# Masked decays on GpSimd: a product with a 0/1 matrix in place of an affine select, in an SSD layer on eight cores

## The chip, the cores and the metric

The kernel runs on the 8 cores of one Trainium2 chip. Each core takes one image of the batch of 8, and the cores exchange nothing. The metric is the device time in microseconds (us) of the slowest core; lower is better. Engines are named as the profile names them: PE is TensorE (PEld its weight load), DVE VectorE, ACT ScalarE, POOL GpSimd, SP SyncE.

## What is computed

The reference normalises an image of 64 x 64 positions and 384 channels by groups, runs a state-space layer over its 4096 positions, adds the result to the image, and runs a second layer of window sums. What the change touches is the decay matrix of the state-space layer:

```
def segsum(x):
    ...
    x_segsum = jnp.cumsum(xe, axis=-2)
    mask_incl = jnp.tril(jnp.ones((T, T), bool), 0)
    return jnp.where(mask_incl, x_segsum, -jnp.inf)
...
A_cumsum = jnp.cumsum(A, axis=-1)
L = jnp.exp(segsum(A))
Y_diag = jnp.einsum('bclhn,bcshn,bhcls,bcshp->bclhp', Cm, Bm, L, X)
```

For each of 12 heads, the decay from position s to position l is the exponential of the sum of A over the positions after s up to l. The kernel gets these sums by a matrix product: a matrix that holds A of position k in row k and column l where k is at most l, and 0 elsewhere, is multiplied by a constant matrix of ones and zeros.

## The kernel before, in words

A core's 4096 positions are cut into 8 tiles of 512 positions, and each tile into 4 pieces of 128 positions; here such a piece is called a slot (`walk_scan`, slots i = 0 to 3 of tile t). Every engine walks the 32 slots in the same order, with its own list of instructions, and the lists are tied together by semaphores. Nothing is scheduled by a program: the order on each engine is the order in which the code is written.

In a slot, PE transposes the positions' channels, computes the decay sums of three groups of four heads, computes projections of the current and of later tiles between them, and then sums the output. The three groups of heads are j = 0, 1, 2, and their decay sums go as follows.

- POOL fills the matrix `a_tri` of one group with the masked values of A: two instructions of 128x512 elements, one for a high part `a_hi` and one for a low part `a_lo` (`mask_decays`, L446 to L453). `a_tri` has two buffers, which alternate by group, so group n waits until PE has used group n - 2 (`decay_summed`).
- PE multiplies them (L753) into the PSUM ring, two matmuls of 512 columns for a group. For j = 2 it first runs an input projection (L541, or L558 in slot 2), then waits for ACT to have read the first group's sums and for POOL's second instruction (`a_tri_ready`).
- ACT takes the exponential into `mix`. DVE multiplies `mix` by `bc_m` (L1338), and PE uses the product in the output sums (L711).

In its list for a slot, POOL first makes `a_tri` of this slot's j = 2, then the inverse root of the variance of the slot before (`ln_root`, L422 and L424), then `a_tri` of j = 0 and 1 of the next slot, in slots 1 and 3 the low part `xz_lo` of an input (L437), and last the gate's product of the slot before (L432). So j = 2 of a slot is asked for and used in the same slot, and j = 0 and 1 are made nearly a slot ahead.

DVE's list for a slot: row statistics of the output, `bc_m`, `bc_scaled` and `x_dt` from PSUM (L1322, L1323, L1326), the three products with `mix` (L1338), the state's update (L1349, L1353), and between them the taps of the next tile's convolution, 48 of L1164 and 9 of L1193 and L1196 in each tile but the last. A tap is a scalar_tensor_tensor that reads two operands in SBUF. PE transposes `bc_scaled` (L761) after the three decay sums of a slot, once `x_dt` is written.

Of the kernel before, what the change touches and what calls it, by code (L numbers as in the profile page):

```python
# [29 lines left out]
ALU = mybir.AluOpType  # L30
# [3 lines left out]
P = 128  # L34
# [14 lines left out]
HG = 4  # L49
# [75 lines left out]
def build(nc, A):  # L125
    with ExitStack() as ctx:
        def sb(name, *shape, dtype=F32):
            return ctx.enter_context(nc.sbuf_tensor(name, list(shape), dtype))

        def sem(name):  # L130
            return ctx.enter_context(nc.semaphore(name))
# [22 lines left out]
        upto = sb("upto", P, P)  # L154
# [39 lines left out]
        a_tri = sb("a_tri", P, 2, 2, HG * P, dtype=F32R)  # L194
# [129 lines left out]
        a_tri_ready = sem("a_tri_ready")  # L324
# [76 lines left out]
        def _(e):  # L401
# [44 lines left out]
            def mask_decays(n):  # L446

                e.wait_ge(decay_summed, START + n - 1)
                for part, src in enumerate((a_hi[:].bitcast(F32), a_lo[:])):
                    a = src[:, n * HG:(n + 1) * HG]  # L450
                    e.affine_select(a_tri[:, n % 2, part].rearrange("p (h l) -> p h l", h=HG),  # L451
                                    a.unsqueeze(2).to_broadcast([P, HG, P]), pattern=[[0, HG], [1, P]], base=0,
                                    channel_multiplier=-1, compare_op=ALU.is_ge, fill=0.0).then_inc(a_tri_ready, 1)  # L453


            acc = conv_out[:, 0, FIRST_POOL]
# [7 lines left out]
            for j in range(2):  # L464
                mask_decays(j)

            def slot(t, u, i, first=False, top=False, left=0):
                s = t * SUBS + i
                mask_decays(s * NG + 2)
                if not first:  # L470
                    ln_root(s - 1)
                if s + 1 < NSUB:
                    for j in range(2):
                        mask_decays((s + 1) * NG + j)
                if i % 2 == 1 and s + 1 < NSUB:
                    xz_low((s + 1) // 2)
                if not first:
                    gate_rows(s - 1, t if i else t - 1, (i - 1) % SUBS)
# [1004 lines left out]
```

## Time and profile before

| | us |
|---|---|
| median of 3 runs | 906.0 (904.47 to 906.15) |
| the profiled execution's own time | 905.44 |
| its span, from the first to the last instruction of its slowest core (core 4) | 903.6 |
| spans of the eight cores | 900.1 to 903.6 |
| PE busy (share of the span) | 825.6 (91%) |
| DVE busy | 718.4 (80%) |
| ACT busy | 555.7 (62%) |
| POOL busy | 384.2 (43%) |

Busy time is the time in which an engine had an instruction under way, waits for a port within the instruction included. The share is an average over stages: a first stage of loading and normalising (to about 100 us), the 32 slots (about 102 to 740 us), and the second layer. The 32 slots are where the changed instructions stand. PE's ends are modelled, and spans on POOL are rough.

### The profile page before, as it was taken

The page shows a single profiled execution, that of the slowest core. Times are in us where ns is not written, and L with a number is a line of the kernel's source. Part 1 is how long each engine was busy: PE and PEld are TensorE (multiplying, and loading weights), DVE is VectorE, ACT ScalarE, POOL GpSimd, SP SyncE. Part 2 cuts the span into 40 slices and gives each one's busy share as a digit, 9 for nine tenths or more (in the row PEclk, how much of TensorE's full clock was granted, in tenths as well). Part 3 has the DMA queues.
Part 4 walks back from the last instruction along what each step waited for, and adds up shares of the span by engine and source line. Part 5 has one row for each costly group of instructions (what it writes and reads, how often), then busy time and mean ns, then how long its engine had stood idle before and what let it go on. Part 6 is the DMA issues. An engine that isn't in the chain of part 4 may idle for free.

```text
span 903.6 us, 15169 instructions; the slowest of 8 cores (900.1 to 903.6 us)
## 1 busy us (share of the span) xinstructions
PE 825.6 (91%) x5726; PEld 703.5 (78%) x5726; DVE 718.4 (80%) x1118; ACT 555.7 (62%) x1086; POOL 384.2 (43%) x389
## 2 busy tenths in 40 slices
PE   0599699999999999999999999999998998699996
PEld 0255477888888888888888888888877877599995
DVE  5789489888989898988989898989885431389896
ACT  0362667657766768576677667685665552288885
POOL 2216534344445434544444454345434411055655
PEclk9999699999999999999999999999999998699998
DMA  8600000000000000000000000000000000011111
GB/s 274 205 1 1 0 2 1 1 19 1 18 18 1 19 1 18 2 18 1 18 1 18 18 1 19 1 19 1 19 1 18 18 2 22 17 45 62 54 54 70
DMA packets 17623, 24.42 MB, mean 27 GB/s; under 512 B 2800, under 2 KB 14096, under 8 KB 17168
## 3 DMA queue, kind: packets, MB, share of 16 engines
q1 hardware_dynamic: 17552, 23.46, 8.0%
q8 instruction: 46, 0.75, 0.4%
q14 instruction: 25, 0.20, 0.1%
HBM read 17.16 MB, written 6.29 MB: 26 GB/s over the span
## 4 chain that ended last, share of the span: by engine, by line
PE 67%; DVE 19%; ACT 4%; issue 4%; POOL 2%; DMA 2%; SPq 1%; DVEq 0%; POOLq 0%; ACTq 0%
PE proj L595 10%; PE proj L541 8%; PE proj L582 8%; DVE conv_out L1164 8%; PE y_sums L711 7%; PE turned L832 5%; PE y_sums L699 3%; PE y_sums L704 3%; PE ring L753 3%; PE ring L842 3%; PE y_sums L842 2%; DVE bc_acc L1196 2%; PE proj L528 2%; DMA xb<-in_x 2%; PE turned L604 2%
## 5 line engine op out<-in xcount | busy, mean ns | idle before, releaser
L1164 DVE SCALAR_TENSOR_TENSOR conv_out<-conv_in,w_conv,conv_out 128x512 f32<-128x512 f32 x336 | 287.9, 920 | 0.0
L451 POOL TENSOR_SCALAR_AFFINE_SELECT a_tri<-a_hi 128x512 fp32r<-128x512 f32 x96 | 76.0, 792 | 169.7 <-PE ring L753 169.7
L432 POOL TENSOR_TENSOR gate<-gate,y_affine 128x768 f32<-128x768 f32 x32 | 78.4, 2450 | 121.2 <-ACT y_affine L872 121.2
L595 PE MATMUL proj<-gate,w_out 128*128 128x256 f32 x540 | 127.2, 386 | 0.0
L595 PEld LDWEIGHTS proj<-gate,w_out 128*128 128x128 f32 x540 | 101.4, 192 | 13.4
L711 PEld LDWEIGHTS y_sums<-x_dt,mix 128*128 128x128 f32 x768 | 97.7, 191 | 14.1 <-DVE mix L1338 5.7
L711 PE MATMUL y_sums<-x_dt,mix 128*128 128x64 f32 x768 | 96.6, 269 | 2.0 <-DVE mix L1338 2.0
L872 ACT ACT_TABLE_LOAD x66 | 84.7, 1283 | 2.5 <-PEq L1475 1.3
L1349 DVE TENSOR_TENSOR gained<-ring,pair_mask 96x256 f32<-96x256 f32 x32 | 13.4, 418 | 89.1 <-PE ring L791 89.1
L872 ACT ACTIVATE gate<-proj 128x512 f32<-128x512 f32 x48 | 28.4, 592 | 86.1 <-PE proj L582 86.1
L451 POOL TENSOR_SCALAR_AFFINE_SELECT a_tri<-a_lo 128x512 fp32r<-128x512 f32 x96 | 80.3, 836 | 0.0
L872 ACT ACTIVATE mix<-ring 128x512 f32<-128x512 f32 x96 | 53.7, 592 | 31.7 <-PE ring L753 31.7
L872 ACT ACTIVATE y_affine<-turned,chan 128x128 f32<-128x128 f32 x192 | 70.2, 463 | 1.0 <-PE turned L604 1.0
L1338 DVE TENSOR_TENSOR mix<-mix,bc_m 128x512 f32<-128x512 f32 x96 | 65.7, 735 | 5.1 <-ACT mix L872 5.0
L753 PE MATMUL ring<-a_tri,after_r 128*128 128x512 f32 x192 | 59.3, 418 | 8.4 <-ACT mix L872 5.5
L437 POOL TENSOR_TENSOR xz_lo<-xb,xz_hi 128x768 fp32r<-128x768 f32 x15 | 32.8, 2184 | 79.5 <-ACT xz_hi L872 79.5
L872 ACT ACTIVATE cs<-ring 96x256 f32<-96x256 f32 x32 | 12.2, 381 | 71.3 <-PE ring L761 71.3
L582 PE MATMUL proj<-xz_hi,w_z_hi 128*128 128x256 f32 x288 | 54.1, 296 | 0.0
L832 PE MATMUL turned<-xres,conv_out 128*128 128x128 f32 x384 | 50.2, 282 | 0.4 <-ACT conv_out L872 0.4
L872 ACT ACTIVATE conv_out<-proj 128x384 f32<-128x384 f32 x86 | 36.3, 493 | 22.2 <-PE proj L823 22.2
L582 PE MATMUL proj<-xz_hi,w_z_lo 128*128 128x256 f32 x288 | 49.7, 281 | 0.0
L582 PE MATMUL proj<-xz_lo,w_z_hi 128*128 128x256 f32 x288 | 49.6, 280 | 0.0
(175 smaller groups left out, 1844.7 us busy)
## 6 DMA issues: line engine op xcount, KB each, us to landing
xb<-in_x SPq DMA_DIRECT2D x8, 768.0 KB, 12.3
xres<-in_x SPq DMA_DIRECT2D x16, 384.0 KB, 3.5
out<-gate SPq DMA_DIRECT2D x32, 192.0 KB, 1.9
gate<-in_w_xbc SPq DMA_DIRECT2D x1, 1152.0 KB, 10.1
conv_out<-in_w_z SPq DMA_DIRECT2D x1, 1152.0 KB, 8.5
w_out<-in_w_out SPq DMA_DIRECT2D x1, 1152.0 KB, 12.3
xres<-in_band_c SPq DMA_DIRECT2D x1, 220.5 KB, 2.9
mix<-in_to_group SPq DMA_DIRECT2D x2, 48.0 KB, 8.1
```

The source lines that it names most:

```text
L432: e.tensor_tensor(v, v, y_affine[:], ALU.mult).then_inc(rows_gated, 1)
L451: e.affine_select(a_tri[:, n % 2, part].rearrange("p (h l) -> p h l", h=HG), a.unsqueeze(2).to_broadcast([P, HG, P]), pattern=[[0, HG], [1 ...
L541: mm = e.matmul(proj_of(tile, c)[:], w[:, k, c * P:(c + 1) * P], x[:, k], start=(n == 0 and k == 0), stop=(n == len(parts) - 1 and k == KC ...
L582: mm = e.matmul(proj[1][:, c * HALF:(c + 1) * HALF], w[:, k, (2 * q + c) * P:(2 * q + c + 1) * P], x[:, k], start=(n == 0 and k == 0), sto ...
L595: mm = e.matmul(proj[1][:, n * HALF:(n + 1) * HALF], w_out[:, k, m * P:(m + 1) * P], gate[:, h, k], start=(k == 0), stop=(k == ZC - 1))
L711: return e.matmul(y_sums[:, h // (HEADS // 2), at:at + HD], mix[:, h // HG, (h % HG) * P:(h % HG + 1) * P], x_dt[:, i % 2, h * HD:(h + 1) ...
L753: mm = e.matmul(ring[j % 2], after_r[:], a_tri[:, (s * NG + j) % 2, part], start=(part == 0), stop=(part == 1))
L832: mm = e.matmul(turned[:, n, k * P:(k + 1) * P], src[:, i % 2, k * P:(k + 1) * P], band, start=True, stop=True)
L842: mm = e.matmul(l1_sums(i)[:, n, BAND_LO[k]:BAND_HI[k]], src[:, i % 2, k * P:(k + 1) * P], band_c[:, k, 0:BAND_HI[k] - BAND_LO[k]], start= ...
L872: return e.activation(out, in_, func, **kw)
L1164: e.scalar_tensor_tensor(out=acc, in0=conv_in[:, c, dy:ROWS + dy, dx:dx + W], scalar=w_conv[:, c, tap:tap + 1], in1=acc, op0=ALU.mult, op1 ...
L1338: e.tensor_tensor(v, v, bc_m[:].unsqueeze(1).to_broadcast([P, HG, P]), ALU.mult).then_inc(mix_ready, 1)
```

## The change

On POOL, each of the 192 affine selects becomes a tensor_tensor product of the same values of A with the matrix `upto`, which the kernel already holds in SBUF (128 x 128, 1 where the row is at most the column, 0 elsewhere). Both operands are broadcast: A along the columns, `upto` over the four heads. The instruction reads two operands in place of one; the output, its type, the waits and the place in POOL's list are as before. No instruction of another engine changes, and no DMA.

```
                 for part, src in enumerate((a_hi[:].bitcast(F32), a_lo[:])):
                     a = src[:, n * HG:(n + 1) * HG]
-                    e.affine_select(a_tri[:, n % 2, part].rearrange("p (h l) -> p h l", h=HG),
-                                    a.unsqueeze(2).to_broadcast([P, HG, P]), pattern=[[0, HG], [1, P]], base=0,
-                                    channel_multiplier=-1, compare_op=ALU.is_ge, fill=0.0).then_inc(a_tri_ready, 1)
+                    e.tensor_tensor(a_tri[:, n % 2, part].rearrange("p (h l) -> p h l", h=HG),
+                                    a.unsqueeze(2).to_broadcast([P, HG, P]), upto[:].unsqueeze(1).to_broadcast([P, HG, P]),
+                                    ALU.mult).then_inc(a_tri_ready, 1)
```

## Rows read from the trace of the kernel before

**Rows 1.** Windows, core 4: us, PE, PEld, DVE, ACT, POOL busy (x), PEclk, DMA, GB/s
```profile
507.37:590.08 82.71, 82.28 (x572) 70.42 (x572) 73.73 (x128) 55.99 (x109) 37.33 (x38) 1.00 0.04 11
672.80:740.00 67.20, 61.59 (x449) 53.56 (x448) 30.34 (x66) 38.56 (x75) 27.43 (x33) 1.00 0.04 13
656.00:661.00 5.00, 3.17 (x20) 2.57 (x19) 4.75 (x13) 3.06 (x5) 2.90 (x6) 1.00 0.01 2
661.00:664.40 3.40, 3.40 (x9) 2.70 (x8) 3.29 (x7) 1.48 (x2) 1.70 (x3) 0.50 0.00 0
```
**Rows 2.** Waits in tile 5 (507.37 to 590.08): us in total, times, longest
```profile
DVE gained L1349 <- PE ring L791: 8.1, 3, 4.0
...
PEld ring L761 <- DVE x_dt L1326: 0.5, 1, 0.5
```
**Rows 3.** POOL's instructions by line, core 4: ns min/median/max, first and last start
```profile
L451 POOL TENSOR_SCALAR_AFFINE_SELECT a_tri<-a_hi x96: 629/637/1282, 94.0 to 734.0; 128x512 fp32r<-128x512 f32 x96
L462 POOL TENSOR_TENSOR conv_out<-conv_out,x_dt x8: 1262/1335/11456, 64.7 to 92.8; 128x512 f32<-128x512 f32 x8
```
**Rows 4.** The same for one broadcast product on POOL, core 0
```profile
L443 POOL TENSOR_TENSOR d_diag<-ident,d_chan x1: 1529/1529/1529, 39.6 to 39.6; 128x768 f32<-128x768 f32 x1
```
**Rows 5.** Timeline, core 4 (start us, us): taps on DVE alone and beside POOL
```profile
522.92 6.71 DVE L1164 SCALAR_TENSOR_TENSOR conv_out<-conv_in,w_conv,conv_out 128x512 f32<-128x512 f32 x10
526.75 4.55 POOL L432 TENSOR_TENSOR gate<-gate,y_affine 128x768 f32<-128x768 f32 x1 [6.09 <-ACT y_affine L872]
71.63 4.75 DVE L1177 SCALAR_TENSOR_TENSOR conv_out<-conv_in,w_conv,conv_out 128x512 f32<-128x512 f32 x4
71.70 3.47 POOL L462 TENSOR_TENSOR conv_out<-conv_out,x_dt 128x512 f32<-128x512 f32 x2
```
**Rows 6.** Timeline, core 4, slot 2 of tile 5: the pair's end, then DVE and PE
```profile
557.56 0.64 POOL L451 TENSOR_SCALAR_AFFINE_SELECT a_tri<-a_lo 128x512 fp32r<-128x512 f32 x1
558.73 0.30 PEld L753 LDWEIGHTS ring<-a_tri,after_r 128*128 128x128 f32 x2 [0.41 <-issue]
559.57 5.19 DVE L1164 SCALAR_TENSOR_TENSOR conv_out<-conv_in,w_conv,conv_out 128x512 f32<-128x512 f32 x6
563.62 1.46 PE L704 MATMUL y_sums<-state_diag,cs 96*128 96x384 f32 x4
565.41 0.77 PE L711 MATMUL y_sums<-x_dt,mix 128*128 128x64 f32 x5 [0.34 <-DVE mix L1338]
```
**Rows 7.** Timeline, core 4: the pair of j = 2 and PE's load, slots 0, 1, 3
```profile
515.54 0.64 POOL L451 TENSOR_SCALAR_AFFINE_SELECT a_tri<-a_lo 128x512 fp32r<-128x512 f32 x1
517.04 0.19 PEld L753 LDWEIGHTS ring<-a_tri,after_r 128*128 128x128 f32 x1
535.27 0.72 POOL L451 TENSOR_SCALAR_AFFINE_SELECT a_tri<-a_hi 128x512 fp32r<-128x512 f32 x1 [3.97 <-PE ring L753]
535.95 1.08 POOL L451 TENSOR_SCALAR_AFFINE_SELECT a_tri<-a_lo 128x512 fp32r<-128x512 f32 x1
537.49 0.30 PEld L753 LDWEIGHTS ring<-a_tri,after_r 128*128 128x128 f32 x2 [0.17 <-ACT mix L872]
576.54 0.63 POOL L451 TENSOR_SCALAR_AFFINE_SELECT a_tri<-a_lo 128x512 fp32r<-128x512 f32 x1
577.53 0.30 PEld L753 LDWEIGHTS ring<-a_tri,after_r 128*128 128x128 f32 x2 [0.17 <-ACT mix L872]
```
**Rows 8.** Timeline, core 4: DVE's waits ending slots 0 and 1, PE's L761 in slot 3
```profile
531.02 0.42 DVE L1349 TENSOR_TENSOR gained<-ring,pair_mask 96x256 f32<-96x256 f32 x1 [1.39 <-PE ring L791]
...
554.84 0.42 DVE L1349 TENSOR_TENSOR gained<-ring,pair_mask 96x256 f32<-96x256 f32 x1 [4.02 <-PE ring L791]
...
583.53 0.42 PE L761 MATMUL ring<-ident,bc_scaled 128*96 128x128 f32 x2
```
**Rows 9.** PE's own waits in the last tile (672.8 to 740)
```profile
PE ring L753 <- ACT mix L872: 3.7, 2, 1.8
PE ring L753 <- POOL a_tri L451: 1.9, 2, 1.0
```

## The prediction

> **What bounds the kernel now.** I read the windows by tile first, then the waits inside one tile, then the timeline at each place where POOL's masked decays are used. Tile 5 stands for the seven tiles that also convolve for a next one (0 to 6). In it PE is busy 82.28 of 82.71 us, DVE 73.73 and POOL 37.33 [rows 1]. PE is the bound, with next to nothing to spare: any microsecond for which PE has to wait is a microsecond of the kernel. DVE comes second; it sits 8.1 us in a tile waiting for PE, at the ends of three of the four slots, and in slots 2 and 3 PE already waits for DVE, 0.34 us for the product with `mix` [rows 6] and 0.5 us of its weight loads for `x_dt` [rows 2]. POOL is idle more than half of the time, which by itself says little: what counts is when its results are due.
>
> **What the change does to an instruction.** It adds and moves nothing; 192 selects become 192 products at the same places. A select of 128x512 takes 0.64 us with no one in its way [rows 3]. The trace of before has no product of this form and size. Two rows bound it. The adds of L462 have two streamed operands of the same size and take 1.26 us at the least [rows 3]. The product that builds `d_diag` has the very form of the new one (a matrix broadcast over groups, a column broadcast along rows) and took 1.53 us for 768 elements on core 0 [rows 4]; by elements alone that is 1.02 us for 512. An instruction has a fixed part too, so I take **1.08 us**, near the row of the same form, and keep 1.02 and 1.26 as ends. A pair of them (back to back, starting 0.05 us before the end of the one before, as the selects do) takes 2 x 1.08 - 0.05 = 2.11 us against 1.22: 0.89 more.
>
> **What it does to DVE.** Ten taps alone take 6.71 us, so one follows the other after 0.66 us [rows 5]. Six taps in slot 2, beside three selects, take 5.19 us where 6 x 0.66 + 0.08 = 4.06 would do [rows 6]: a select that meets a tap holds it up by 0.38 us, 0.26 less than the select lasts. Four taps of L1177 beside two adds of L462 take 4.75 where 2.73 would do [rows 5]: 1.01 us for each add, 0.25 less than it lasts. So a new product that meets a tap or another DVE instruction with two operands in SBUF holds it up by some 1.08 - 0.25 = 0.83 us: **0.45 us more than the select did**. The Trainium skill (SBUF — State Buffer, Who interferes with whom) says that the port pair these two engines share is held for the whole instruction. By that, the hold would be 1.08 us, slots 2 and 3 would cost 3.2 and 2.8 us, and the whole would come to 960 us, in the band of the second rival. The rows show a quarter of a microsecond less, and they decide.
>
> **Where it lies on the path.** The pair for j = 2 is asked for and used in the same slot. I count how long before PE's load the second select ends; in the last tile, where PE waits for it, the load follows 0.11 us behind, so that much is no slack.
>
> - Slot 0: ends 516.18, PE loads at 517.04 [rows 7]; slack 0.76, DVE then reads PSUM and is not in the way. 0.89 - 0.76 = 0.13 us late.
> - Slot 1: the taps run beside it. The first select takes 0.72, the second 1.08 and ends at 537.03; PE loads at 537.49 [rows 7]; slack 0.35. With products: the first 0.72 + 0.45 = 1.17, one tap of 0.66, the second 1.00 after it, 2.83 in all against 1.76. 1.07 - 0.35 = 0.72 us late.
> - Slot 2: ends 558.20, load at 558.73 [rows 6]; slack 0.42; 0.47 us late.
> - Slot 3: ends 577.17, load at 577.53 [rows 7]; slack 0.25; 0.64 us late.
>
> The four other products of a slot (j = 0 and 1 of the next) follow the pair, which ends at 516.18 in slot 0, and are used just before the next pair is asked for, at 535.27 [rows 7]: 19 us for some 5 us of work, so their own length costs nothing. They hold up DVE, and there the cover differs by slot.
>
> - Slot 0: DVE loses about 4 x 0.45 = 1.8 us (a little more, since four products meet it for three and a half selects). At the slot's end it waits 1.39 us for PE [rows 8], and the 0.4 us left over fall on the state's update, which starts at 531.02 and which PE needs for the next slot's decay sums, just ahead of 535.27 [rows 7, 8]. It costs nothing.
> - Slot 1: about 2.7 us with the pair, covered by the wait of 4.02 us at its end [rows 8]. Were that cover gone, it would cost up to 2.7 us a tile.
> - Slot 2: no cover. Three selects meet the six taps; four products will: 3 x 0.45 + 0.83 = 2.2 us. The product with `mix` is already what PE waits for: PE was done with L704 at 565.08 and went on at 565.41 [rows 6]. It goes on 2.2 us later; the 0.47 of the pair lies inside that.
> - Slot 3: no cover. The products run beside the nine small taps (L1193, L1196), and `x_dt` behind them is what PE's L761 at 583.53 already waits for [rows 2, 8]. 4 x 0.45 = 1.8 us, the pair's 0.64 inside.
>
> A tile: 0.13 + 0.72 + 2.2 + 1.8 = 4.85 us; seven tiles, 34.0 us. In the last tile DVE has no taps (30.34 us busy of 67.20, [rows 1]), but PE already waits there for the selects twice, in slots 0 and 2 [rows 9]: 2 x 0.89 = 1.8 us; in slots 1 and 3 the slack is 0.9 us and covers it.
>
> **The clock.** After one PE wait of 1.8 us near 659 us the granted clock was 0.50, the 1.2 GHz level, for 3.4 us [rows 1]: half of that, 1.7 us, is lost. After the two waits of 1.8 us in the last tile it stayed at 1.00 [rows 1, 9]. The new wait of 2 us in slot 2 is of that size. One in three over seven tiles gives 7 x 1.7 / 3 = 4 us; the ends are 0 and, with one such stretch in every tile, 12 us.
>
> **Sum.** 34.0 + 1.8 + 4 = 39.8 us on the profiled execution's own 905.44: 945.2. That execution is 0.6 us under the median of 906.0, so **946 us**, 4.4% slower.
>
> **Rivals.**
>
> - *DVE keeps the port and POOL yields.* The gate product at 526.75 took 4.55 us, because the taps went on back to back until DVE ran dry [rows 5]. If the new products mostly wait like that, DVE loses nothing, and only the four late pairs stay: 0.13 + 0.72 + 0.47 + 0.64 = 1.96 us a tile, 13.7 in seven, and 1.8: 921 us. For it: that row, and the longest add of L462 at 11.46 us [rows 3]. Against it: where POOL has several instructions in a row, tap and POOL instruction take turns, as in the six taps of slot 2 and the four of L1177. A pair for j = 2 that waits so would also be late by a tap or more.
> - *The product costs what a streamed add costs.* At 1.26 us and 1.01 us of hold, the slots give 0.5, 1.1, 2.9 and 2.5, so 7.0 a tile and 49 in seven, 2.5 in the last tile, and with the half clock after one wait in each tile 12 more: 969 us; a second such wait in some tiles carries it to 978.
> - *Not slower: POOL's idle time takes it.* PE meets the pair only where its slack ends. If a broadcast operand were read so cheaply that the product stayed under about 0.8 us, the pairs would grow by at most 0.35, inside the slack of slots 0 to 2, and with a hold near the select's DVE would lose nothing: 906 us. The 1.53 us of `d_diag` speak against it: 0.8 us for two thirds of the elements would need a fixed part below nothing.
> - *Faster.* A product shorter than the select would give back the waits of slots 2 and 3, some 0.4 us a tile, 903 us. No row shows a two-operand instruction of this size under 1 us.
>
> **How the numbers follow.** Turns between the engines at 1.02 to 1.1 us a product (935 to 958 us): 0.55. The streamed price or more clock loss (958 to 978): 0.23. POOL yields (920 to 935): 0.17. No change: 0.04. Faster: 0.01. The range leaves out the last two and a tail at each end: 920 to 978. About 0.2% is what a measurement of this kernel can tell from no change. Faster 0.01, within 0.2% 0.04, slower 0.95.
>
> **What would show it.** In the profile after, L451 is a tensor_tensor with a minimum near 1.08 us; the six taps of slot 2 take over 7 us; PE's waits name `mix` in slot 2 (about 2 us), `x_dt` in slot 3 (1 to 1.7) and `a_tri` in slots 1 and 3; a tile takes about 88 us; POOL is busy some 90 us more. The prediction is wrong in its main step if the taps keep their pace while products of POOL last 2 to 5 us (the first rival), if the minimum of L451 is far from 1.08, or if PE's waits are for something else, such as the gate product or `xz_lo` that come later in POOL's list.

## The result and the profile after

The changed kernel takes **948.4 us**, median of 4 runs (945.79 to 957.31), against 906.0 of the kernel before in the same comparison (904.47 to 906.15): a ratio of 1.049 [1.042, 1.056]. The forecast was 946 us, with 920 to 978 as its range. In some runs here a group of cores shows a lower granted clock than the others and sets the time (cores 6 and 7 in the profiled run of the change), so from here on times are those of runs without such a group (for the change 945.8 and 946.0 us, 39.9 us or 4.4% above the kernel before), and traces are read on core 4, which is in no such group in any of them but one, which is named.

The windows of core 4 after the change: a tile between its first PE line of one slot 0 and the next, then slots 0 to 2 of the last tile, then two stretches of half clock. The columns are those of [rows 1].

```profile
538.20:625.30 87.10, 82.79 (x573) 70.41 (x572) 82.83 (x127) 56.13 (x109) 46.42 (x38) 1.00 0.03 10
450.50:538.20 87.70, 84.11 (x573) 71.96 (x572) 83.44 (x127) 56.03 (x109) 46.50 (x38) 0.98 0.03 10
711.20:728.60 17.40, 15.60 (x114) 13.82 (x114) 6.67 (x16) 8.74 (x18) 9.73 (x9) 0.90 0.09 24
728.60:752.00 23.40, 21.57 (x132) 18.38 (x132) 8.03 (x19) 11.96 (x22) 11.43 (x10) 0.93 0.00 1
752.00:769.50 17.50, 15.69 (x115) 13.92 (x114) 8.28 (x17) 8.74 (x18) 9.94 (x9) 0.90 0.07 23
506.00:509.40 3.40, 3.40 (x18) 3.40 (x17) 3.40 (x4) 0.38 (x1) 1.38 (x1) 0.50 0.00 0
693.70:697.10 3.40, 3.40 (x10) 2.69 (x9) 3.26 (x5) 1.48 (x2) 3.40 (x5) 0.50 0.00 0
```

The same three slots of the last tile before the change:

```profile
678.50:693.70 15.20, 14.22 (x115) 12.54 (x114) 7.13 (x16) 8.74 (x18) 7.45 (x9) 1.00 0.09 27
693.70:715.40 21.70, 19.87 (x132) 17.18 (x132) 8.35 (x19) 11.96 (x22) 9.24 (x10) 1.00 0.00 1
715.40:730.70 15.30, 14.32 (x115) 12.64 (x114) 7.81 (x17) 8.74 (x18) 6.99 (x9) 1.00 0.09 27
```

In the tile at full clock, PE does the same work (82.79 us, 82.28 before [rows 1]) in 87.10 us where it had 82.71. It idles 4.3 us, where it had 0.4, and that is nearly all of the cost. DVE is now busy for 95% of the tile: its instructions are the same, 9.1 us longer. POOL has grown by the same 9.1 us. In the last tile something else shows: PE's own busy time grows (14.22 to 15.60, 19.87 to 21.57, 14.32 to 15.69), with the granted clock at 0.90 to 0.93 in place of 1.00.

Slot by slot, from the first PE instruction of L731 in one slot to the next:

| | slot 0 | 1 | 2 | 3 | tile |
|---|---|---|---|---|---|
| before | 18.2 | 23.8 | 16.2 | 24.5 | 82.7 |
| after, full clock | 18.2 | 24.2 | 18.2 | 26.5 | 87.1 |
| after, with one stretch of half clock in slot 2 | 18.2 | 24.2 | 19.8 | 25.5 | 87.7 |
| last tile, before | 15.2 | 21.7 | 15.2 | | 52.2 |
| last tile, after | 17.4 | 23.4 | 17.5 | | 58.3 |

Seven tiles go from 576.3 to 608.9 us (+32.6), the three slots of the last one add 6.1, the rest of core 4 gives back 0.3: 38.4, the difference of its spans (903.57 and 941.94).

What PE and DVE wait for in the tile from 538.2 to 625.3 (total us, times, longest):

```profile
DVE gained L1349 <- PE ring L791: 3.4, 2, 2.7
...
PE y_sums L711 <- DVE mix L1338: 1.9, 1, 1.9
...
PE ring L761 <- DVE x_dt L1326: 1.5, 1, 1.5
...
PE ring L753 <- POOL a_tri L451: 0.9, 3, 0.4
```

and in slots 0 to 2 of the last tile with the one behind them (711.2 to 778.4), to be held against [rows 9]:

```profile
PE ring L753 <- ACT mix L872: 3.7, 2, 1.8
PE ring L753 <- POOL a_tri L451: 3.6, 2, 1.8
```

Two waits for DVE stand where almost none was, 1.9 and 1.5 us; DVE's own idle time at the slots' ends has shrunk from 8.1 us [rows 2] to 3.4. In the last tile the two waits for `a_tri` have grown by 0.85 us each.

The products by line, core 4 (ns, minimum, median, maximum):

```profile
L451 POOL TENSOR_TENSOR a_tri<-a_hi,upto x96: 1035/1083/1690, 84.3 to 772.8; 128x512 fp32r<-128x512 f32 x96
L451 POOL TENSOR_TENSOR a_tri<-a_lo,upto x96: 1034/1482/1489, 85.7 to 773.8; 128x512 fp32r<-128x512 f32 x96
```

The timeline of core 4 in slots 0, 1 and 2 of that tile (start, us): the pair, PE's load, and the taps beside the products.

```profile
539.40 1.04 POOL L451 TENSOR_TENSOR a_tri<-a_hi,upto 128x512 fp32r<-128x512 f32 x1 [5.77 <-PE ring L753]
540.40 1.04 POOL L451 TENSOR_TENSOR a_tri<-a_lo,upto 128x512 fp32r<-128x512 f32 x1
...
541.56 0.35 PEld L753 LDWEIGHTS ring<-a_tri,after_r 128*128 128x128 f32 x2
541.64 4.30 DVE L1164 SCALAR_TENSOR_TENSOR conv_out<-conv_in,w_conv,conv_out 128x512 f32<-128x512 f32 x4
...
559.68 1.04 POOL L451 TENSOR_TENSOR a_tri<-a_hi,upto 128x512 fp32r<-128x512 f32 x1 [6.57 <-PE ring L753]
559.96 2.75 DVE L1164 SCALAR_TENSOR_TENSOR conv_out<-conv_in,w_conv,conv_out 128x512 f32<-128x512 f32 x2
560.68 1.49 POOL L451 TENSOR_TENSOR a_tri<-a_lo,upto 128x512 fp32r<-128x512 f32 x1
...
583.96 0.70 PE L753 MATMUL ring<-a_tri,after_r 128*128 128x512 f32 x2 [0.38 <-POOL a_tri L451]
584.37 7.21 DVE L1164 SCALAR_TENSOR_TENSOR conv_out<-conv_in,w_conv,conv_out 128x512 f32<-128x512 f32 x6
...
592.23 1.10 PE L711 MATMUL y_sums<-x_dt,mix 128*128 128x64 f32 x8 [1.93 <-DVE mix L1338]
```

A product alone takes 1.04 us, one that takes turns with taps 1.48. Six taps beside four products take 7.21 us; alone they would take some 4.05 (the pace of [rows 5]), so each product holds DVE up by 3.16 / 4 = 0.79 us. Two of them beside the four taps at 541.64 give the same: (4.30 - 2.73) / 2 = 0.79. A select held it up by 0.38 [rows 6].

### The profile page after: what moved, and what is told of

It is laid out like the page before. It is cut to its first block, busy times and chain, and to the rows that moved or that the text cites. A ratio compares the mean times of both kernels' runs of the same rounds, so it can differ in the third digit from the quotient of the medians.

```text
span 955.4 us, 15168 instructions; the slowest of 8 cores (939.8 to 955.4 us)
## 1 busy us (share of the span) xinstructions
PE 856.8 (90%) x5726; PEld 729.8 (76%) x5726; DVE 783.5 (82%) x1118; ACT 557.0 (58%) x1086; POOL 458.2 (48%) x389
## 4 chain that ended last, share of the span: by engine, by line
PE 52%; DVE 26%; issue 8%; ACT 6%; POOL 4%; SPq 2%; DMA 1%; DVEq 0%; POOLq 0%; ACTq 0%
PE proj L595 10%; DVE conv_out L1164 9%; PE y_sums L711 5%; PE proj L541 5%; PE proj L582 5%; PE turned L832 5%; DVE bc_acc L1196 4%; PE y_sums L699 2%; DVE conv_out L1177 2%; PE ring L753 2%; PE ring L842 2%; PE y_sums L704 2%; PE y_sums L842 2%; ACT y_affine L872 2%; POOL a_tri L451 2%
## 5 line engine op out<-in xcount | busy, mean ns | idle before, releaser
L1164 DVE SCALAR_TENSOR_TENSOR conv_out<-conv_in,w_conv,conv_out 128x512 f32<-128x512 f32 x336 | 315.8, 1001 | 0.0
L451 POOL TENSOR_TENSOR a_tri<-a_hi,upto 128x512 fp32r<-128x512 f32 x96 | 122.0, 1271 | 214.5 <-PE ring L753 214.5
L595 PE MATMUL proj<-gate,w_out 128*128 128x256 f32 x540 | 134.6, 402 | 0.0
L451 POOL TENSOR_TENSOR a_tri<-a_lo,upto 128x512 fp32r<-128x512 f32 x96 | 124.9, 1301 | 0.0
L711 PEld LDWEIGHTS y_sums<-x_dt,mix 128*128 128x128 f32 x768 | 104.5, 203 | 24.2 <-DVE mix L1338 15.5
L711 PE MATMUL y_sums<-x_dt,mix 128*128 128x64 f32 x768 | 103.1, 281 | 11.0 <-DVE mix L1338 11.0
L432 POOL TENSOR_TENSOR gate<-gate,y_affine 128x768 f32<-128x768 f32 x32 | 66.1, 2066 | 80.0 <-ACT y_affine L872 80.0
L1338 DVE TENSOR_TENSOR mix<-mix,bc_m 128x512 f32<-128x512 f32 x96 | 81.3, 897 | 5.3 <-ACT mix L872 5.2
L872 ACT ACTIVATE mix<-ring 128x512 f32<-128x512 f32 x96 | 53.7, 593 | 40.2 <-PE ring L753 39.8
L753 PEld LDWEIGHTS ring<-a_tri,after_r 128*128 128x128 f32 x192 | 33.4, 197 | 28.6 <-ACT mix L872 12.3
L699 PEld LDWEIGHTS y_sums<-d_diag,conv_out 128*128 128x128 f32 x384 | 48.8, 198 | 1.8
```

The costliest lines, as they stand in the source:

```text
L432: e.tensor_tensor(v, v, y_affine[:], ALU.mult).then_inc(rows_gated, 1)
L451: e.tensor_tensor(a_tri[:, n % 2, part].rearrange("p (h l) -> p h l", h=HG), a.unsqueeze(2).to_broadcast([P, HG, P]), upto[:].unsqueeze(1) ...
L595: mm = e.matmul(proj[1][:, n * HALF:(n + 1) * HALF], w_out[:, k, m * P:(m + 1) * P], gate[:, h, k], start=(k == 0), stop=(k == ZC - 1))
L699: return e.matmul(y_sums[:, c // KC, (c % KC) * P:(c % KC + 1) * P], conv_out[:, u, c, tok], d_diag[:, c], start=(c % KC == 0), stop=False ...
L711: return e.matmul(y_sums[:, h // (HEADS // 2), at:at + HD], mix[:, h // HG, (h % HG) * P:(h % HG + 1) * P], x_dt[:, i % 2, h * HD:(h + 1) ...
L753: mm = e.matmul(ring[j % 2], after_r[:], a_tri[:, (s * NG + j) % 2, part], start=(part == 0), stop=(part == 1))
```

## The experiments

All start from the changed kernel and edit only how a masked decay is made. The kernel before took 904.1 to 906.9 us beside them.

**1. Where the cost is made: the pair, or the other four products.** A product only for group 2, the pair that is used in the slot that asks for it; a select for groups 0 and 1. And the reverse, with `n % NG != 2`.

```
+                    if n % NG == 2:
                         e.tensor_tensor(a_tri[:, n % 2, part].rearrange("p (h l) -> p h l", h=HG),
...
+                    else:
+                        e.affine_select(a_tri[:, n % 2, part].rearrange("p (h l) -> p h l", h=HG),
...
```

> Products for the pair of j = 2 alone (64 of 192), selects for j = 0 and 1. The theory (two separate costs: a late pair, and DVE held at the port by the products of j = 0 and 1) expects what the late pair alone costs: slot 0 as in the kernel before, slots 1, 2 and 3 longer by some 0.4 to 0.6 us each, about 1.4 us a tile and 10 in seven, and in the last tile 2 us of lateness with some more for the clock: 916 to 924 us. PE's waits in a middle tile name a_tri, and not more than before mix or x_dt. The rival (only the late pair costs anything, DVE gives nothing away) expects nearly the whole loss here: 938 to 948 us.

Measured: 922.1 to 922.8 us, ratio 1.0199 [1.0182, 1.0217]. A tile's slots are 18.2, 24.8, 16.6, 24.8 (+1.7), the last tile's 17.5, 23.4, 17.5. In a tile PE waits 1.4 us for `a_tri`, and for `mix` no more than before (0.3). Slot 1 costs more than was expected, 1.0.

> Products for j = 0 and 1 alone (128 of 192), selects for the pair of j = 2. The theory expects the port's part: slot 2 longer by some 2 us and slot 3 by 1 to 1.7, slots 0 and 1 as before, so 3 to 3.7 us a tile, 21 to 26 in seven, and nothing in the last tile, which has no taps: 926 to 932 us. PE's waits in a middle tile name mix in slot 2 and x_dt in slot 3. The rival (only the late pair costs) expects 905 to 908 us, since these products are due 13 to 19 us later.

Measured: 930.9 to 933.4 us, ratio 1.0307 [1.0289, 1.0325], at the upper end of what was expected and a little over. Slots of 18.2, 23.9, 17.6 and 26.1 (or 19.2 and 25.0), +3.1 to +3.6 a tile. In the last tile the slots are 15.2, 21.7 and 15.2 as before on three cores; on the five others, core 4 among them, slot 1 takes 23.4, with a stretch of half clock that was not expected.

The two parts make more than the whole: 1.99% and 3.07%, some 46 us together, where the change costs 39.9. In slots 2 and 3 they come close to the change (1.8 and 1.9 us together, 2.0 and 2.0 in the change). In slot 1 they do not: the pair alone costs 1.0, the change 0.4. With the pair alone, the taps of slot 1 start 1.4 us ahead of it, both its products take turns with them, and it takes 3.03 us. In the change DVE is later, held up by the products of slot 0, its taps start behind the pair, and the pair takes 2.49. Six tenths of the two parts lie with products that no one is in a hurry for, through DVE. The pair alone costs the last tile as much as the change does.

**2. Which of those four products cost.** Products for groups 0 and 1 only where they are made in slots 0 and 1, for use one slot later, hence `in (1, 2)`; then only where they are made in slots 2 and 3, with `in (3, 0)`.

```
+                    if n % NG != 2 and (n // NG) % SUBS in (1, 2):
```

> Products only for the pairs of groups 0 and 1 that are made in slots 0 and 1, selects elsewhere (8 of the 24 pairs of a head sweep). Theory (there the pair lies under other work, and the cost of these groups is made in slots 2 and 3): seven tiles by 0.1 to 0.5 us, 905 to 909 us. Rival (each product costs its hold wherever it stands, so half of the 1.031 of the kernel with products for groups 0 and 1): 917 to 920 us.

Measured: 908.9 to 909.1 us, ratio 1.0027 [1.0011, 1.0043]; slots 18.2, 23.9, 16.2, 24.5. Most of what is left lies in slot 2 of the first tile on core 4 (20.7 us for 18.3), where PE waits 2.5 us for `gained` in place of 1.0 and the stretch at 0.50 is 6.8 us long in place of 3.4.

> The other half: products for the pairs of groups 0 and 1 that are made in slots 2 and 3. Theory: nearly all of what both halves cost together, 928 to 934 us. Rival (by count): 917 to 920 us.

Measured: 929.5 to 929.9 us, ratio 1.0254 [1.0224, 1.0283]. PE's waits in the tile from 529.6 to 615.6 name what is late:

```profile
PE y_sums L716 <- DVE mix L1343: 1.8, 1, 1.8
PE ring L766 <- DVE x_dt L1331: 0.4, 1, 0.4
```

The same instruction, the same number of times, costs 0.1 us a tile in one half of the slots and over 3 us in the other. The count of products is no measure of their cost; the cover in [rows 8] is.

**3. What sets the length and the hold.** Four kernels change the instruction itself. The first makes each product of four tensor_scalar instructions, one for each head, that read `upto` and take the column as a scalar:

```
+                    for h in range(HG):
+                        ins = e.tensor_scalar(a_tri[:, n % 2, part, h * P:(h + 1) * P], upto[:], a[:, h:h + 1], None, ALU.mult)
+                    ins.then_inc(a_tri_ready, 1)
```

> Each product becomes four, one for each head, with A as the operand of one value per row: POOL then streams one operand of 128x128 (the matrix) in place of two of 128x512. The theory (what holds DVE is the time for which POOL reads operands in SBUF, not the length of its instruction) expects four instructions to last about as long as a product, 1 to 1.3 us, and to hold DVE for no longer than a select, 0.4 us: the pairs stay late, mix and x_dt do not, so about the time of the first experiment, 915 to 930 us. The rival (DVE is held for the instruction's length less a quarter of a microsecond, whatever it reads) expects a hold of 0.8 to 1 us and 942 to 965 us.

Measured: 1130 us (1097 to 1188), far from both. POOL's instructions by line and a timeline of taps beside them:

```profile
L452 POOL TENSOR_SCALAR a_tri<-upto,a_hi x384: 593/603/2920, 94.8 to 956.0; 128x128 fp32r<-128x128 f32 x192
```
```profile
601.53 3.96 DVE L1164 SCALAR_TENSOR_TENSOR conv_out<-conv_in,w_conv,conv_out 128x512 f32<-128x512 f32 x5
```
```profile
PE ring L753 <- POOL a_tri L452: 127.3, 32, 5.3
```

One of these small instructions takes 0.59 us at the least, so four make 2.3, and PE waits 127 us in all for the pairs. The mean granted clock of core 4 was 0.846 here, so part of the time is PE's clock, and no ratio is given. Both expectations had taken the length from the number of elements, and neither had a row of this form. The same trace has a second result: five taps beside these instructions take 3.96 us where some 3.39 would do, some 0.11 us for each that they meet, though it lasts 0.6 alone.

The second writes `upto` out four times, so that the product reads it whole instead of repeating one copy:

```
-                                    a.unsqueeze(2).to_broadcast([P, HG, P]), upto[:].unsqueeze(1).to_broadcast([P, HG, P]),
+                                    a.unsqueeze(2).to_broadcast([P, HG, P]), upto_wide[:].rearrange("p (h l) -> p h l", h=HG),
...
+            e.tensor_copy(upto_wide[:].rearrange("p (h l) -> p h l", h=HG), upto[:].unsqueeze(1).to_broadcast([P, HG, P])).then_inc(wide_ready, 1)
+            e.wait_ge(wide_ready, 1)
```

> The 0/1 matrix is written out four times in SBUF and the product reads it whole instead of repeating one copy; the values are the same. Theory (the price goes with the elements that the product reads, 2x512 either way): the product still takes 1.04 us alone and holds VectorE 0.78, so the time stays within 3 us of the change, 944 to 950 us. Rival (the repeated operand is what keeps the product short; streamed, it costs what L462's streamed product does): 1.26 us alone, a hold of about 1.0, tiles 1.5 to 2.5 us longer again, 955 to 970 us.

Measured: 946.4 to 946.5 us, ratio 1.0438 [1.0408, 1.0468]; the products take 1.03 us at the least, six taps beside four of them:

```profile
585.03 7.19 DVE L1168 SCALAR_TENSOR_TENSOR conv_out<-conv_in,w_conv,conv_out 128x512 f32<-128x512 f32 x6
```

Repeating the matrix makes it neither cheaper nor dearer. A product with both operands streamed was not tried.

The third has the repeated column alone, times 1.0:

```
+                    e.tensor_scalar(a_tri[:, n % 2, part].rearrange("p (h l) -> p h l", h=HG),
+                                    a.unsqueeze(2).to_broadcast([P, HG, P]), 1.0, None, ALU.mult).then_inc(a_tri_ready, 1)
```

> The masked decays are a product of the repeated column with the constant 1.0, without the 0/1 matrix: the triangle is left unmasked. Theory (it is the second operand's 512 elements that lengthen the instruction and its hold): 0.6 to 0.7 us alone, a hold of 0.35 to 0.45 as with the select, 903 to 910 us. Rival (any arithmetic instruction of GpSimd costs this, the operand count does not matter): 1.0 us or more and a hold of 0.7 to 0.8, 940 to 950 us.

Measured: 941.6 us, some 35 above the kernel before; over all four runs 941.6 to 955.5, ratio 1.046 [1.028, 1.064]. The instruction, six taps beside it, and PE's waits in a tile (530.8 to 617):

```profile
L451 POOL TENSOR_SCALAR a_tri<-a_hi x96: 1484/1608/2037, 95.3 to 768.2; 128x512 fp32r<-128x512 f32 x96
```
```profile
577.48 1.49 POOL L451 TENSOR_SCALAR a_tri<-a_lo 128x512 fp32r<-128x512 f32 x1
578.61 4.76 DVE L1163 SCALAR_TENSOR_TENSOR conv_out<-conv_in,w_conv,conv_out 128x512 f32<-128x512 f32 x6
```
```profile
PE ring L752 <- POOL a_tri L451: 3.6, 4, 1.3
```

Half of the theory holds and half falls. The hold is that of a select: six taps meet two of the instructions and take 4.76, (4.76 - 4.05) / 2 = 0.35 us each. The length is not: 1.48 us, longer than the product with two operands. The time lands near that of the change, as the rival had it, for another reason. PE waits for neither `mix` nor `x_dt`; slots 2 and 3 cost 0.8 each where the change costs 2.0. But the pair, now 2.9 us, is late in all four slots (19.1, 25.0, 17.0, 25.3) and in the last tile (19.7, 24.3, 18.3). This kernel is the change with a select's hold and a length 0.44 us greater.

The fourth makes each masked decay twice by a select, first into a spare buffer, and waits for the first:

```
+                    select(spare[:]).then_inc(spare_ready, 1)
+                    e.wait_ge(spare_ready, 2 * n + part + 1)
+                    select(a_tri[:, n % 2, part]).then_inc(a_tri_ready, 1)
```

> Selects as before, but each is made twice in a row, first into a spare buffer that nothing reads. One select lasts 0.64 us and holds a tap for 0.38, two 1.25 to 1.35 and 0.76: the length is above and the hold about that of a product (1.04 and 0.79 in the profile of the changed kernel). The theory (time on POOL and time at the port are all that the product changes) expects the loss of the change or a little more: 942 to 956 us. The rival (an instruction of two operands gets in DVE's way by something of its own, and the length does not matter) expects less than half of it, 906 to 922 us.

Measured: 958.5 to 963.1 us, ratio 1.0618 [1.0584, 1.0651], above the expected stretch. The selects keep their size, and so does the hold:

```profile
591.22 0.63 POOL L454 TENSOR_SCALAR_AFFINE_SELECT spare<-a_lo 128x512 fp32r<-128x512 f32 x1
591.92 0.63 POOL L454 TENSOR_SCALAR_AFFINE_SELECT a_tri<-a_lo 128x512 fp32r<-128x512 f32 x1
592.52 5.55 DVE L1171 SCALAR_TENSOR_TENSOR conv_out<-conv_in,w_conv,conv_out 128x512 f32<-128x512 f32 x6
```

Six taps beside four selects: (5.55 - 4.05) / 4 = 0.38. The pair takes 2.63 us in place of 2.04, because each second select starts some 0.07 us after the first has ended, and that was left out of the expectation. Its slots are 18.7, 25.9, 17.0, 26.7: late pairs again, and PE's waits name `a_tri` alone. Only four of the eight selects that follow the pair meet the six taps ahead of `mix`, so these taps lose 1.5 us where the change's lose 3.2. The kernel shows what a longer pair costs; it does not show that two holds of a select cost what the hold of a product does.

**4. The last tile.** Products only there, and products everywhere else, with `<`.

```
+                    if n >= (TILES - 1) * SUBS * NG:
```

> Products for the 12 pairs of the last tile alone, selects in the seven tiles ahead. Theory (the last tile pays 5.6 us of its own: the longer pair keeps TensorE waiting in every slot, and each wait is followed by a half-clock stretch): its first three slots go from 15.2, 21.7, 15.2 to 17.4, 23.4, 17.5, and the time is 910 to 912 us. Rival (the prediction's 1.8 us for that tile stands, and the half-clock stretches there are the after-effect of the seven tiles that the products slowed): slots of 16.1, 22.3, 16.1 without half-clock stretches, 906.5 to 908.5 us.

Measured: 912.6 to 913.3 us, 0.6 over the expected stretch, beside 905.9 for the kernel before. The slots are 17.6, 23.4 and 17.6:

```profile
676.60:694.20 17.60, 15.80 (x115) 14.04 (x114) 6.93 (x16) 8.73 (x18) 9.73 (x9) 0.90 0.07 23
694.20:717.60 23.40, 21.57 (x133) 18.33 (x132) 8.09 (x19) 11.95 (x22) 11.42 (x10) 0.93 0.00 1
717.60:735.20 17.60, 15.80 (x115) 14.03 (x114) 8.28 (x17) 8.73 (x18) 9.93 (x9) 0.90 0.07 23
```

Six of the eight cores have these three stretches, core 1 has the first alone, and core 5 has none. Core 5 waits as long (twice 1.8 us for `a_tri`, as core 4), and its slots are 16.1, 21.7 and 16.1:

```profile
677.40:693.50 16.10, 14.30 (x115) 12.62 (x114) 7.10 (x16) 8.74 (x18) 9.73 (x9) 1.00 0.08 25
...
715.20:731.30 16.10, 14.30 (x115) 12.62 (x114) 8.30 (x17) 8.74 (x18) 9.94 (x9) 1.00 0.09 25
```

> The other part: products in the seven tiles, selects for the 12 pairs of the last one. Theory: the last tile's slots are 15.2, 21.7, 15.2 as in the kernel before, seven tiles cost 32 to 34 us, and the time is 939 to 942 us. Rival (as above): about 2 us less than the change, 944 to 946.5 us, with half-clock stretches left in the last tile.

Measured: 938.8 to 940.2 us, 33 to 34 above the kernel before. PE's waits from 712 to 779 and the three slots are those of before:

```profile
PE ring L758 <- POOL a_tri L456: 2.0, 2, 1.0
```
```profile
727.30:749.00 21.70, 19.87 (x132) 17.18 (x131) 8.35 (x19) 11.95 (x22) 9.24 (x10) 1.00 0.00 1
```

On none of the eight cores does the last tile have a stretch of half clock here. It comes with the tile's own twelve pairs, not from what the seven tiles did before it; on core 5 above, those pairs bring the waits and no half clock. The two parts give some 7 and 33 us, 40 together, what the change costs.

## Why the prediction came out, and where it did not

- **The length of a product**: predicted 1.08 us, between 1.02 and 1.26; measured 1.04. POOL is busy 72 us more, where some 90 were forecast. That the row of the same form was nearer than the streamed adds is borne out. But the reason is not the repeated matrix, since it takes as long when streamed (experiment 3).
- **The hold**: predicted 0.83 us, 0.45 more than a select's; measured 0.79, 0.41 more. Right in size, but "0.25 less than it lasts" is not the rule: it fits the select, the product and the streamed add, but with one operand the instruction lasts 1.48 us and holds 0.35. The rivals by which POOL yields, or nothing is lost, fall with the six taps at 584.37: tap and product take turns. So does the streamed price.
- **Slot 0**: 0.13 predicted, 0.0 measured. The pair takes 0.82 us more, not 0.89, and PE's first load comes 0.12 us after its end; that is 0.07 us later in the slot than before, and delays nothing.
- **Slot 1**: 0.72 predicted, 0.4 measured. The pair takes 2.49 us, not 2.83: the taps now start 0.28 us after it (559.96 against 559.68), so its first product meets none. That is an effect of the other products on DVE, which the prediction did not see: with the pair alone, slot 1 costs 1.0 (experiment 1).
- **Slots 2 and 3**: 2.2 and 1.8 predicted, 2.0 and 2.0 measured, by the waits that were named. In slot 2, PE waits 0.4 us for the pair and 1.6 more than before for `mix`; in slot 3, 0.3 for the pair and 1.5 for `x_dt`.
- **Cover**: predicted that the four other products cost nothing in slots 0 and 1. Experiment 2 shows it: 0.1 us a tile, the first tile apart.
- **A tile**: 4.85 predicted, 4.4 at full clock.
- **The clock in the seven tiles**: 4 us predicted, about 2 found: the seven tiles cost 32.6 us, and seven like the one at full clock would cost 30.7. Four tiles of core 4 have a stretch of 3.4 us at 0.50 (the 1.2 GHz level) in slot 2 that the kernel before has not. It costs 1.6 us there, and in three of them 1.0 comes back in slot 3, where PE has less to wait for: 0.6 a tile.
- **The last tile is the term that was mis-sized**: "2 x 0.89 = 1.8 us" came to 6.1. The waits are as forecast (3.6 us for `a_tri` where 1.9 was). What was missed is the clock. The prediction took from the kernel before that after waits of 1.8 us it stayed at 1.00 here; with the longer waits for `a_tri` each of the three slots has a stretch at 0.50, and PE's busy time grows by 1.4, 1.7 and 1.4 us, 4.5 in all. Experiment 4 puts this cost in the last tile alone, and on its core 5, where the clock stays at 1.00, that tile costs 1.6 us.

The terms come to 32.6 + 6.1 - 0.3 = 38.4 us on core 4 against the 39.8 of the sum. The seven tiles with their clock were put some 5 us too high, the last tile 4.3 too low, so that the total is nearer than its parts: that it comes so near is luck.

What stays open: which waits take the clock to 0.50. Equal waits do it in one place and not in another. In slot 2 the same waits (0.4 us for the pair, 1.9 for `mix`) come with a stretch in four tiles of core 4, and without one in the tile at full clock. In slot 1 of the last tile PE idles 1.83 us before the change and after it; the clock stays at 1.00 before and falls after. Longer waits in the slots on either side are not needed for that: with products for groups 0 and 1 alone (experiment 1) they are those of before, 1.0 us each, and core 4 has the stretch in slot 1 all the same:

```profile
720.20:743.70 23.50, 21.67 (x133) 18.49 (x132) 9.70 (x19) 11.95 (x22) 10.88 (x10) 0.93 0.00 1
```

They are not enough either, as core 5 shows in experiment 4.

## What to carry to other kernels

An instruction on an engine that is half idle can still set the time: its own length counts where its result is waited for, and beside that it costs what it takes from its neighbour, in the slots where that neighbour has no cover. So cost a change of POOL twice, by its length where its result is waited for and by its hold on DVE wherever they meet, and look up the cover for each slot; here four products cost 0.1 us in two slots together and some 1.6 us in each of the two others. Where PE already waits, allow for the granted clock: 1.7 us more of waiting came with 4.5 us more of busy time here, and with none on one core of experiment 4.

## What the runs showed of the hardware

- **The hold does not follow from how long POOL's instruction lasts.** A tensor_scalar of 128 elements holds a tap up by some 0.11 us of its 0.60; a select of 512 by 0.38 of 0.64; a tensor_scalar of 512 by 0.35 of 1.48; a product of 2 x 512 by 0.79 of 1.04. In these four it grows with the elements that POOL reads; but the adds of L462, which read 2 x 512 too, hold a tap by 1.01 of 1.26 [rows 5], so their number is not the whole rule. The Trainium skill (SBUF — State Buffer, Who interferes with whom) says that a VectorE instruction with two SBUF inputs contends with a GpSimd instruction that reads SBUF; the taps agree. The prediction cites the same section for a pair that is held for the whole instruction; each of these holds is shorter than the instruction.
- **A one-operand tensor_scalar on POOL is dearer here than a two-operand tensor_tensor of the same size**: 1.48 us against 1.04 for 128x512. One of 128x128 takes 0.59.
- **When PE waits, later work can slow too**: three slots of the last tile lose 4.5 us of busy time to stretches at the 1.2 GHz level, after waits for `a_tri` that grew by only 0.85 us each. On core 5 of experiment 4 the same waits come with none.
